# Expert numbers loaded one at a time, and two tiles' patch products moved among tile 0's first steps

## The diff under test

1. The expert numbers of the 23 tiles were loaded from SBUF into registers of TensorE by four loads of up to six registers, ahead of the first expert product. Now the first tile takes expert 0 and the last one expert 7 as constants, and the others are loaded one register at a time: tile 1's behind the up products of tile 0, tile j+2's behind the up products of tile j+1.
2. The patch products of tiles 2 and 3 write two banks of attention (`at[1][0]` and `at[1][1]`) and no longer wait for the queries of tiles 0 and 1 to leave a projection bank. They, and the steps of slot -1, are written out in a new order ahead of the slots; the steps of slot 0 stay, without the patch products of tile 3.

```diff
--- before.py
+++ after.py
@@ -61,6 +61,7 @@
 EPS = 1e-5
 RING = 4
 LATE = 6
+EARLY = (2, 3)
 PIECES = ((LATE, 2), (0, 2), (2, 2), (4, 2))
 
 
@@ -248,6 +249,10 @@
 
         def heads(ap):
             return ap.rearrange("p (h j d) -> p h j d", h=HEADS, j=2)
+
+        def embed_bank(g):
+
+            return at[1][g - 2] if g in EARLY else pj[g % 2][0]
 
         def shared_banks(g):
 
@@ -599,7 +604,7 @@
 
             def embedded(g):
                 dve.wait_ge(s["emb"], g + 1)
-                nc.vector.tensor_tensor(acc[:, g, :], pj[g % 2][0][:, 0:D], posb[:], ALU.add).then_inc(s["h_ok"], 1)
+                nc.vector.tensor_tensor(acc[:, g, :], embed_bank(g)[:, 0:D], posb[:], ALU.add).then_inc(s["h_ok"], 1)
                 stats(g, acc[:, g, :], 0, "h_ok", "h")
 
             def norm_tokens(g):
@@ -907,12 +912,12 @@
                 u = g % 2
                 if ks[0] == 0:
                     pe.wait_ge(x_in[u], 16 * (g // 2 + 1))
-                    if g > 1:
+                    if g > max(EARLY):
                         pe.wait_ge(s["qT_ok"], g - 1)
                 elif g == 0:
                     pe.wait_ge(s["ld_emb1"], 16)
                 for k in ks:
-                    m = nc.tensor.matmul(pj[u][0][:, 0:D], xt[u][:, k, :], wemb[:, k, :], start=k == 0, stop=k == KF - 1)
+                    m = nc.tensor.matmul(embed_bank(g)[:, 0:D], xt[u][:, k, :], wemb[:, k, :], start=k == 0, stop=k == KF - 1)
                 if ks[-1] == KF - 1:
                     m.then_inc(s["emb"], 1)
 
@@ -1024,13 +1029,15 @@
                 if c == TILES + 1:
                     shared_up(2, 1)
                     shared_down(1)
-                run(embed_a, c + 3)
+                if c > 0:
+                    run(embed_a, c + 3)
                 if c == TILES - 2:
                     shared_up(1, 0)
                 run(exps_t, c)
                 if c == TILES - 3:
                     shared_up(0, 0)
-                run(embed_b, c + 3)
+                if c > 0:
+                    run(embed_b, c + 3)
                 if c == TILES - 2:
                     shared_up(0, 1)
                 if c == TILES - 1:
@@ -1104,15 +1111,30 @@
             for g in (0, 1):
                 embed_a(g)
                 embed_b(g)
-            for g in (0, 1):
-                tokens_t(g)
-                q_latent(g)
+            tokens_t(0)
+            q_latent(0)
+            embed_a(2)
+            tokens_t(1)
+            embed(2, (3,))
+            q_latent(1)
             latent_t(0)
+            embed(2, (4,))
             values(0)
             keys(0)
             queries_t(0)
+            embed(2, (5,))
             keys_t(0)
-            for c in SLOTS:
+            embed_a(3)
+            latent_t(1)
+            embed_b(3)
+            scores(0)
+            tokens_t(2)
+            values(1)
+            keys(1)
+            q_latent(2)
+            queries_t(1)
+            keys_t(1)
+            for c in SLOTS[1:]:
                 slot(c)
 
             def shared_up2(g):
@@ -1148,15 +1170,14 @@
                 pe.wait_ge(gat[j % RING], 16 * (1 + j // RING))
                 transposed(bank[j % 2], xg[j % RING], KD, "xgT_ps")
 
-            expert_reg = [pe.alloc_register(f"expert{n}") for n in range(SLOT_TILES)]
-
-            def expert_numbers():
-
-                pe.wait_ge(s["et_ok"], 1)
-                for n in range(0, SLOT_TILES, 6):
-                    m = min(n + 6, SLOT_TILES)
-                    pe.load(expert_reg[n:m], ti[0:1, n:m])
-                return [pe.snap(r, min_val=0, max_val=E - 1) for r in expert_reg]
+            of = {0: 0, SLOT_TILES - 1: E - 1}
+
+            def expert_number(j):
+
+                if j not in of and j < SLOT_TILES:
+                    reg = pe.alloc_register(f"expert{j}")
+                    pe.load([reg], ti[0:1, j:j + 1])
+                    of[j] = pe.snap(reg, min_val=0, max_val=E - 1)
 
             def of_expert(e, high, low, n):
 
@@ -1191,17 +1212,19 @@
             gathered(0)
             gathered(1)
             shared_down(LATE - 1)
-            of = expert_numbers()
 
             def weights_split(kind, j):
                 if j < E:
                     pe.wait_ge(s["w_low"], NEED.index((kind, j if kind == 13 else j // 2 * 2)) + 1)
 
             up(0, up_weights(of[0]))
+            pe.wait_ge(s["et_ok"], 1)
+            expert_number(1)
             gathered(2)
             for j in range(SLOT_TILES):
                 if j + 1 < SLOT_TILES:
                     up(j + 1, up_weights(of[j + 1]))
+                    expert_number(j + 2)
                 if j + 3 < SLOT_TILES:
                     gathered(j + 3)
                 hidden(j)
```

## What the kernel has to compute

```python
h = patches(x) @ W.T + b + pos_emb                       # 768 features -> 256
xn = layernorm(h)
q = rope(xn @ W_q)                                       # 16 heads of 16
lat = layernorm(xn @ W_dkv) * ln_gamma + ln_beta         # 64 wide
k, v = rope(lat @ W_uk), lat @ W_uv
h = h + softmax(causal(q @ k.T / 4)) @ v @ W_o           # within an image
xt = layernorm(h)
scores = softmax(xt @ gate_w.T)
idx = top_k(scores + gate_bias, 2)
y = sum over e: gate_e * ((silu(xt @ w1[e].T) * (xt @ w3[e].T)) @ w2[e].T)
z = (silu(xt @ sw1.T) * (xt @ sw3.T)) @ sw2.T
return h + y + z
```

## The kernel as it stood

| | |
|---|---|
| median of 3 executions | 221.01 us (220.76 to 224.43) |
| the profiled execution: time, span | 220.21 us, 218.4 us |
| granted TensorE clock, mean | 0.991 |
| busy: TensorE, VectorE, ScalarE, GpSimd | 200.3, 147.0, 97.1, 79.0 us |
| TensorE busy in 10:13, 13:16, 16:20, 20:24, 24:28 us | 2.46, 1.75, 2.96, 3.14, 3.67 us |
| TensorE busy in 28:32, 40:50, 50:60, 60:80 us | 4.00, 10.00, 10.00, 20.00 us |
| TensorE busy in 130:140 us, granted clock | 5.20 us, 0.97 |
| TensorE busy in 140:150 us, granted clock | 10.00 us, 0.86 |
| TensorE busy in 150:200 us | 49.22 us |

### One profiled run, no edit

One profiled execution on the slowest core, in us unless ns is written; L12 is line 12 of the kernel. 1 busy time (PEld: TensorE's weight loads), 2 busy tenths in 40 slices (PEclk: granted clock), 3 DMA queues, 4 the chain that ended last, 5 costly groups with the idle time before them and its releaser, 6 DMA issues.

```text
span 218.4 us, 4096 instructions
## 1 busy us (share of the span) xinstructions
PE 200.3 (92%) x1418; PEld 149.4 (68%) x1418; DVE 147.0 (67%) x393; ACT 97.1 (44%) x250; POOL 79.0 (36%) x117
## 2 busy tenths in 40 slices
PE   7967899999999999998979987399999999998993
PEld 3635677787878766556636685388888888886472
DVE  0255577887886898686698977069966655664264
ACT  2013663664666586464633312044445445544220
POOL 9235131513324161012000027136777777634200
PEclk9999999999999999999999999799999999999999
DMA  6990247265726535544000003111333233311394
GB/s 224 362 394 27 37 102 222 46 201 127 243 43 188 131 88 119 127 157 168 24 0 0 3 2 98 48 48 48 104 109 105 96 96 102 93 61 59 112 345 171
DMA packets 28867, 25.82 MB, mean 118 GB/s; under 512 B 19120, under 2 KB 22192, under 8 KB 28720
## 3 DMA queue, kind: packets, MB, share of 16 engines
q1 hardware_dynamic: 24480, 16.80, 26.2%
q0 software_dynamic: 2208, 6.03, 8.9%
q10 hardware_dynamic: 2160, 2.74, 3.6%
HBM read 19.39 MB, written 6.16 MB: 117 GB/s over the span
## 4 chain that ended last, share of the span: by engine, by line
PE 66%; DVE 13%; DMA 9%; issue 4%; ACT 4%; POOL 2%; ACTq 1%; SPq 0%; DVEq 0%; POOLq 0%
PE bank L894 39%; PE bank L900 9%; PE bank L915 7%; PE bank L972 7%; DMA xt<-xp 4%; DMA blk<-y_rows 3%; PE bank L1095 2%; DVE we13l L706 2%; PE bank L1139 2%; ACT blk L458 1%; DVE kr L858 1%; DMA qc<-xn_rows,tb 1%; DMA y_rows<-ks,tb 1%; DVE we2l L706 1%; DVE kr L855 1%
## 5 line engine op out<-in xcount | busy, mean ns | idle before, releaser
L358 POOL TENSOR_TENSOR st<-st,cst 128x1 f32<-128x1 f32 x24 | 14.6, 607 | 62.9 <-DVE st L591 62.9
L894 PE MATMUL bank<-we13h,xgT 128*128 x92 | 30.1, 409 | 3.8 <-issue 3.5
L894 PE MATMUL bank<-wgs,xn2T 128*128 128x512 f32 (+1 forms) x96 | 33.1, 476 | 0.0
L458 ACT ACTIVATE blk<-bank,cst 128x256 f32<-128x256 f32 x64 | 25.0, 483 | 7.4 <-PE bank L900 7.4
L855 DVE SCALAR_TENSOR_TENSOR kr<-qr,bank 128x256 f32<-128x256 f32 x23 | 9.6, 419 | 21.7 <-ACT qr L550 21.7
L405 POOL DMA_INDIRECT qc<-xn_rows,tb x12 | 12.4, 1032 | 30.8 <-DVE tb L832 27.4
L915 PE MATMUL bank<-wemb,xt 128*128 128x256 f32 x96 | 23.2, 383 | 0.2 <-DMA xt<-xp 0.2
L894 PEld LDWEIGHTS bank<-wgs,xn2T 128*128 128x128 f32 x96 | 15.7, 191 | 10.7 <-issue 10.5
L550 ACT ACTIVATE qr<-bank 128x256 f32<-128x256 f32 x23 | 8.8, 383 | 29.5 <-PE bank L894 29.5
L894 PEld LDWEIGHTS bank<-we13h,xgT 128*128 128x128 f32 x92 | 16.2, 195 | 6.3 <-issue 4.4
L894 PE MATMUL bank<-we2h,ehT 128*128 x92 | 20.5, 304 | 0.0
(11 more groups left out here) (146 smaller groups left out, 408.2 us busy)
## 6 DMA issues: line engine op xcount, KB each, us to landing
we<-w_e SPq DMA_DIRECT2D x8, 512.0 KB, 4.3
xt<-xp SPq DMA_DIRECT2D x7, 384.0 KB, 4.4
we<-w_e SPq DMA_DIRECT2D x8, 256.0 KB, 4.5
blk<-y_rows SPq DMA_DIRECT2D x4, 512.0 KB, 5.4
wgs<-w_gs SPq DMA_DIRECT2D x1, 1032.0 KB, 9.7
v_rows<-blk ACTq DMA_DIRECT2D x8, 128.0 KB, 2.7
blk<-v_rows SPq DMA_DIRECT2D x64, 16.0 KB, 2.3
xn_rows<-xn SPq DMA_DIRECT2D x8, 128.0 KB, 1.9
```

Source lines behind the costliest of these rows:

```text
L358: nc.gpsimd.tensor_tensor(st[u][:, src + 1:src + 2], st[u][:, src:src + 1], cst[:, C_MHALF:C_MHALF + 1], ALU.pow).then_inc(s[tag + "_rstd" ...
L458: m = nc.scalar.activation(kx[u][:, :, hd, :], pj[u][1][:, 0:D].rearrange("p (a k) -> p a k", k=T), ACT.Copy, scale=cst[:, C_HEAD + hd:C_H ...
L894: m = nc.tensor.matmul(dst, a, b, start=n == 0, stop=n == len(pairs) - 1)
```

## Timing with the edit

The edit saved 1.0% of the run time.

The changed kernel took 219.9 us (median of 20 executions, 217.18 to 223.03), the kernel before 221.4 us beside it (20 executions, 219.76 to 224.77). The ratio is 0.990, with a 95% interval of 0.9865 to 0.9935: some 2.2 us less, where 3.6 us were forecast. The ratio leaves out each kernel's executions that were over 1.5% longer than its fastest, and the profiled one of the kernel after is such a one; the medians of all twenty differ by 1.5 us. The change is small, but clear of noise.

What follows compares the result with a forecast made beforehand. Both touched places were taken as bounded by program order on TensorE. From 221.0 us, 5.1 came off for the expert stop and 1.5 was added for the start: 217.4 us, range 215.2 to 220.4.

Steps and rivals of the forecast that it cites:

- the stop ahead of the first expert: Between last shared product and first expert's: removing TensorE's 3.54 us stop and 1.53 us of half clock saves 5.1 us.
- single loads are hidden: Behind each expert tile's products: a load costs at most about 0.9 us, behind 1.39 us of products, taken as hidden.
- the strongest rival: Expert tiles: loads wait until TensorE's queue drains; 21 exposed, 19 us, about 236 us; slower by over 2% had 0.13.
- the wait itself: Kernel start: TensorE reaches tile 2's patch products at about 14.2 us and waits for data landing at 16.3 us.
- the loss at the start: Attention start: later keys and scores, less the slack, lose 2.1 - 0.6 = 1.5 us.
- delay of tile 0's keys: Kernel start: tile 1's queries precede tile 0's latent transpose, moving tile 0's keys and scores by some 2.1 us.
- slack between the last key block and the scores: Tile 1's attention: key blocks ended at 32.01, scores started at 32.63; 0.6 us of the delay is absorbed.
- no clock was charged for the new stop: Behind the wait for tile 2's patches: six passes counted at 1.46 us, with no half-clock term.

## Review

### Why the prediction had the direction right and the gain too large

**The main cause.** The change is two changes of opposite sign. By the ratios, loading the expert numbers behind products takes 6.1 us off (alone: 215.23 us beside 221.66, ratio 0.9726); moving the patch products adds 4.8 us (alone: 225.71 us, ratio 1.0215). Both together measured 2.2 us less, a ratio of 0.990. The loss comes in the main from TensorE's wait of 2.0 us for tile 2's patches and the half clock that can follow it: with these patches issued earlier on the DMA queue and TensorE's program left as changed, the kernel took 216.09 us, a ratio of 0.9765, some 3.0 us less than the changed kernel. The executions at full clock part the two: with the numbers' part alone they took 215.2 us (median of four), with the whole change 218.3 us (median of the six at 0.999 to 1.000), 3.0 us of loss; the median of all twenty, 219.9 us, lies 1.6 us higher, and that is the clock.

**Right: the stop ahead of the first expert.** The prediction put the stop of 3.54 us and the half clock behind it (2.92 us for six products that take 1.39) at 5.1 us. With this part alone the expert stage stood 5.1 us earlier in the profile (TensorE takes over from VectorE at 153.37 us for 158.46). By time it was 6.1 us (4.7 to 7.4), so the term may be 1 us short; part of that can be that the profiled execution before, at 220.21 us, was 1.4 us under the median that the time is held against. In the kernel with the patch products alone, which keeps the stop, the half clock went on through the second expert tile, 2.56 us for 1.39, so the price of the clock behind one and the same stop differs from one profile to the other.

**Right: single loads are hidden.** The prediction feared at most 0.9 us for each and placed it behind 1.39 us of products. With the numbers' part alone, the second tile's products follow the first's without a gap, and the last transfer of the chain starts 5.0 us earlier (201.13 us for 206.15), so nothing of the 5.1 us is lost among the loads between. Put ahead of the products, 23 single loads stopped TensorE for 7.31 us, 0.32 us for each. That also kills the strongest rival, a load that drains the queue first: 21 exposed loads would have added 7 us by this measurement. The Trainium skill (Advanced Engine Details and Errata, "Sequencer Loop") says that while a control instruction executes, other engine instructions can be read and queued. The gapless products around the loads agree with it, if a register load is such an instruction.

**Right: the wait itself.** The prediction had TensorE wait for tile 2's patches from about 14.2 us until they landed at 16 to 17 us, read from the 7.0 us that their DMA took before, and the products started at 16.43, after 2.03 us of waiting (16.63 and 2.06 us with the patches' part alone).

**Wrong: the size of the loss at the start.** The prediction put 2.1 us of delay of tile 0's keys less 0.6 us of slack between the last key block and the scores, 1.5 us. With this part alone the loss measured 4.8 us (2.8 to 6.7). In the profile of the patches' part alone, whose clock stayed at 1.00 in this stretch, tile 1's scores started 2.9 us later (35.52 for 32.63), and the last product ahead of the experts likewise 2.9 us. The terms that were mis-sized:

- The delay of tile 0's keys was 2.6 us, not 2.1 (23.13 us for 20.53). Part of that is a slip in the sum: patches at 16.3 us and 1.46 us of passes give 17.76 us, which is 2.4 us behind 15.38, not 2.1. The rest is that the products started at 16.63 us, not at 16.3.
- The new order makes ScalarE's key blocks later by some 0.9 us by itself. Tile 2's query product now stands ahead of the transposes of tile 1's queries and keys and waits 0.81 us for a copy; ScalarE's copies and key blocks follow later, and the last key block ended at 32.89 us for 32.01 even with the patches in time. The prediction held the order to change nothing in this chain. 2.6 + 0.9 - 0.6 gives the 2.9 us.

**Wrong: no clock was charged for the new stop.** The prediction priced the half clock behind the old stop, but let TensorE run at full speed behind the one that the change makes. In the profile after, the granted clock is 0.59 and 0.56 in 16:18 and 18:20, behind a stretch with 0.40 us of work in two, and 0.50 in 38:42, behind 0.72 us of work in two. The last shared product ahead of the experts started 7.1 us later than before (141.49 for 134.40); 2.9 us of that is wait and order, so up to 4.2 us is the clock, in this execution. With the patches' part alone the wait was as long (2.06 us) and the clock stayed at 1.00, so it doesn't always fall: the changed kernel's executions at a mean clock of 0.999 to 1.000 took 217.2 to 218.9 us, and those at 0.977 took 221.6 to 223.0 us. The median lies between. With the patches in time the clock still fell once, to 0.50 in 32:34, behind 0.71 us of work in 30:32: the order makes a dry stretch of its own. The Trainium skill tells of such a pattern (TensorE: Matmul & The Clock Gate, "HAM oscillation — how this bites in real kernels"): where products wait for a DMA, the next ones start throttled. This case's six passes, 2.92 us for 1.46 behind the wait, agree; the same passes with the patches' part alone, 1.56 us behind a wait of 2.06 us, do not.

**Luck in the number.** Both terms were too small, the gain by some 1.0 us (6.1 for 5.1) and the loss by 3.3 us (4.8 for 1.5), and these errors work against each other. The executions at full clock lie around the predicted 217.4 us for that reason: there the loss was 3.0 us and not 1.5, and the gain made up for most of the difference.

**Why filling idle time brought nothing.** Before the change TensorE was busy for only 1.75 us of 13:16 and 2.96 us of 16:20, which looks like room for the patch products. With the data in time the moved products do fill it (3.00 of 3 us, 3.85 of 4), and then TensorE runs dry later: 2.15 us busy in 28:32, where it was 4.00, and in that execution the half clock followed. The start is paced by the passage from TensorE to VectorE and ScalarE and back (before the change TensorE idled 1.05 us for VectorE's normalized tokens of tile 1, 0.46 us for ScalarE's copy of them and 0.78 us for VectorE's turned keys), and the moved products had been covering a later gap in it. That version (ratio 0.9765) isn't better than the numbers' part alone (0.9726) as far as the intervals tell.

What stays open: why the clock fell in some executions and not in others with the same stops, and whether the numbers' part alone gained 5 or 6 us (by its profile 5.1, by time 6.1). The 5.3 us that the patches' part added to its profile are accounted for: 2.9 at the start, 1.2 in the second expert tile's half clock, and 1.2 in the last transfer, which took 7.28 us for 6.13.

### What to carry to other kernels

Before moving products ahead into idle time of TensorE, look up when their data lands: here the product that waited 2.03 us held up all that stood behind it in TensorE's program, tile 1's transposes to 19.15 us from 15.38. Charge every new stop of TensorE with the clock as well, as one credits every stop taken away. And where idle time comes from a chain through other engines, see first which gap the moved work was covering: here filling the early one only opened a later one.

### What the hardware showed that I hadn't expected

By an estimate from two stops (3.54 us for four loads, 7.31 us for 23, each time 23 registers), a load of TensorE registers from SBUF costs about 0.20 us for each load instruction and 0.12 us or more for each register with its `snap` ((3.54 - 4 x 0.20) / 23), if the stops show all of it. Behind 1.4 us of products single loads cost nothing. The half clock behind the same stop of 3.5 us lasted some 3 us in one profile (139.83 to about 142.8 us) and some 5.8 us in another (142.71 to about 148.5 us).
